# Causal attention on one core: batches written out, value products two items at a time, and the first pass's mask added inside VectorE's maximum

## The diff under test

- The loop over four middle batches is written out in full, like the batches around it.
- In the first pass the mask on the diagonal block was added by a second matrix product (identity x mask). Now VectorE adds it in one `tensor_tensor_reduce`, which writes the masked scores back to PSUM and gives the maximum. The mask has 512 columns, zero but for the last 128.
- The value products come for two items in every eighth beat rather than for one in every fourth; the ring of exponentials has 4 places, not 3.
- The bias of the values was put in by three one-row products. VectorE now adds it as it empties PSUM. The gate's small operations are done once per batch rather than eight times, and GpSimd multiplies the values by the gate. Some slots are moved by a beat or so.

```diff
-AV_LAG, AV_BEAT = 1, 2
-RING = 3
+AV_LAG, AV_BEAT = 2, 2
+RING = 4
...
-            with eng.Fori(2, B - 2) as b:
-                step(b, 0, True)
-                step(b, 1, True)
-            for b, hg in ((B - 2, 0), (B - 2, 1), (B - 1, 0), (B - 1, 1), (B, 0)):
+            for b, hg in [(b, hg) for b in range(2, B) for hg in range(2)] + [(B, 0)]:
                 step(b, hg, False)
...
-                        v.tensor_reduce(m2[:, i, j, c:c + 1], psS[:, n % 3, 0:w], AX.X, ALU.max).then_inc(mx, 1)
+                        if a + w == P * (j + 1):
+                            v.tensor_tensor_reduce(out=psS[:, n % 3, 0:w], in0=psS[:, n % 3, 0:w], in1=mask_qk[:, 512 - w:512], scale=1.0,
+                                                   scalar=-3e38, op0=ALU.add, op1=ALU.max, accum_out=m2[:, i, j, c:c + 1]).then_inc(mx, 1)
+                        else:
+                            v.tensor_reduce(m2[:, i, j, c:c + 1], psS[:, n % 3, 0:w], AX.X, ALU.max).then_inc(mx, 1)
...
-                        o = psM[:, (P + 1) * part:(P + 1) * (part + 1)]
                         tok = P * (2 * t + part)
-                        for c in range(PARTS):
-                            pe.matmul(o, ones_row[:], bvp[:, c, g, :], start=c == 0, stop=False)
+                        C = P if g else P + 1
                         for kt in range(KT):
-                            last = pe.matmul(o, xnT[:, kt, tok:tok + P], wv[:, kt, g, :], start=False, stop=kt == KT - 1)
+                            last = pe.matmul(psM[:, C * part:C * part + C], xnT[:, kt, tok:tok + P], wv[:, kt, g, 0:C],
+                                             start=kt == 0, stop=kt == KT - 1)
...
-                        diag = a + w == P * (j + 1)
-                        last = pe.matmul(psS[:, n % 3, 0:w], qs[g1][0:QK_ROWS, i, P * j:P * j + P],
-                                         ks[g1][0:QK_ROWS, i, a:a + w], start=True, stop=not diag)
-                        if diag:
-                            last = pe.matmul(psS[:, n % 3, w - P:w], ident_b[:], mask_qk[:], start=False, stop=True)
-                        last.then_inc(sc, 1)
+                        pe.matmul(psS[:, n % 3, 0:w], qs[g1][0:QK_ROWS, i, P * j:P * j + P],
+                                  ks[g1][0:QK_ROWS, i, a:a + w], start=True, stop=True).then_inc(sc, 1)
...
-                    if h == AV_BEAT and (f["main"] if m >= AV_LAG else f["tail"]):
-                        pu, pm = item_back(u, m, AV_LAG)
-                        values(pu, pm, hg if m >= AV_LAG else 1 - hg)
+                    if h == AV_BEAT and m % 2 == 1 and (f["main"] if m > AV_LAG else f["tail"]):
+                        for lag in (AV_LAG + 1, AV_LAG):
+                            pu, pm = item_back(u, m, lag)
+                            values(pu, pm, hg if m > AV_LAG else 1 - hg)
...
+                    if f["vals"] and n == VX0_SLOT:
+
+                        need(pool, v_gate, 3 * (b + 2))
+                        need(pool, v_sum, 8 * (b + 1) + 4)
+                        pool.tensor_tensor(vx[0][:, :, :, 0:HD], vx[0][:, :, :, 0:HD],
+                                           gate[:, 3, :].unsqueeze(2).unsqueeze(3).to_broadcast([P, NT, HG, HD]),
+                                           ALU.mult).then_inc(vx_ok[0], 1)
```

More of the change, by code:

```diff
@@ L69, in causal_attention @@
         ident_b = sb("ident_b", [P, P], BF16)
-        mask_qk = sb("mask_qk", [P, P], BF16)
+        mask_qk = sb("mask_qk", [P, 512], BF16)
         mask_kq = sb("mask_kq", [P, P], BF16)
-        ones_row = sb("ones_row", [1, P], BF16)
         wqk = sb("wqk", [P, KT, 2 * H])
         wv = sb("wv", [P, KT, 2, P + 1])
-        bv = sb("bv", [1, 2, P + 1])
-        bvr = sb("bvr", [1, 2, P + 1])
-        bvp = sb("bvp", [1, PARTS, 2, P + 1], BF16)
+        bv = sb("bv", [P, 2, P])
+        bg = sb("bg", [P, 1])
         wo = sb("wo", [P, KT, H])
@@ L111, in causal_attention @@
         vst = sb("vst", [P, NT, P])
-        gate = sb("gate", [P, 4, 2])
+        gate = sb("gate", [P, 4, NT])
         m2 = sb("m2", [P, HG, NT, 2])
@@ L147, in causal_attention @@
         v_gate = sem("v_gate")
-        v_clip = sem("v_clip")
-        v_gated = sem("v_gated")
-        v_cp = sem("v_cp")
+        v_sum = sem("v_sum")
+        vx_ok = [sem(f"vx{g}_ok") for g in range(2)]
         pj_ps = sem("pj_ps")
@@ L186, in causal_attention @@
         FIRST = 3 * KT + 4
-        WEIGHTS = 2 * (2 * KT + 2) + KT + 1 + ROUTES
+        WEIGHTS = 2 * KT + KT + 1 + 1 + KT + 1 + ROUTES
         S_ITEMS = [(j, c, a, w) for j in range(NT) for c, (a, w) in enumerate(s_chunks(j))]
@@ L192, in causal_attention @@
         ITEMS = NQD * NCH
-        M1_SLOT = 6
+        M1_SLOT = 7
         XT_SLOT = (9, 12, 15, 18)
-        PJ_SLOT = {0: (21, 27, 33, 39), 1: (9, 15, 21, 27)}
-        AT_SLOT = (48, 51, 54, 57)
+        PJ_SLOT = {0: (23, 28, 33, 39), 1: (9, 15, 20, 26)}
+        AT_SLOT = (48, 51, 55, 58)
         Y_SLOT = (66, 71, 76, 81)
-        V_SLOT = (36, 41, 46, 51, 65, 70, 75, 80)
-        OT_SLOT = {0: {45: 3, 60: 0, 86: 1, 89: 2}, 1: {33: 3, 56: 0, 62: 1, 85: 2}}
-        M0_SLOT = {0: 63, 1: 59}
+        V_SLOT = (36, 41, 47, 52, 65, 71, 76, 81)
+        GATE_SLOT, VX0_SLOT, VX1_SLOT = 55, 64, 10
+        OT_SLOT = {0: {45: 3, 61: 0, 87: 1, 90: 2}, 1: {32: 3, 55: 0, 61: 1, 85: 2}}
+        M0_SLOT = {0: 63, 1: 58}
         M0_CHAIN = BEATS // 2 + 1
@@ L222, in evac_of @@
             if kind == "v":
-                return v_gated, 8 * (b + 1) + k + 1
+                return v_sum, 8 * (b + 1) + k + 1
             if kind == "xt":
@@ L304, in _ @@
                     sp.dma_start(wv[:, kt, g, 0:P], w_qkvT[rows, 2 * H + P * g:2 * H + P * g + P]).then_inc(w_in, 16)
-                    sp.dma_start(wv[:, kt, g, P:P + 1], w_ent[:, rows].rearrange("a p -> p a")).then_inc(w_in, 16)
-                sp.dma_start(bv[:, g, 0:P], b_qkv[2 * H + P * g:2 * H + P * g + P].rearrange("(a p) -> a p", a=1)).then_inc(w_in, 16)
-                sp.dma_start(bv[:, g, P:P + 1], b_ent.rearrange("(a p) -> a p", a=1)).then_inc(w_in, 16)
+            for kt in range(KT):
+                sp.dma_start(wv[:, kt, 0, P:P + 1], w_ent[:, P * kt:P * kt + P].rearrange("a p -> p a")).then_inc(w_in, 16)
+            sp.dma_start(bv[:].rearrange("p g c -> p (g c)"), b_qkv[2 * H:3 * H].rearrange("(a n) -> a n", a=1).to_broadcast([P, H]))\
+              .then_inc(w_in, 16)
+            sp.dma_start(bg[:], b_ent.rearrange("(a n) -> a n", a=1).to_broadcast([P, 1])).then_inc(w_in, 16)
             for kt in range(KT):
@@ L392, in _ @@
                                    pattern=[[-1, P]], channel_multiplier=1).then_inc(consts, 1)
-            pool.affine_select(out=mask_qk[:], in_=mask_qk[:], compare_op=ALU.is_ge, fill=NEG, base=0,
+            pool.affine_select(out=mask_qk[:, 512 - P:512], in_=mask_qk[:, 512 - P:512], compare_op=ALU.is_ge, fill=NEG, base=0,
                                pattern=[[-1, P]], channel_multiplier=1).then_inc(consts, 1)
@@ L425, in step @@
                         deviations(b + 2)
+                    if f["vals"] and n == VX0_SLOT:
[4 more added lines that the diff above has]
+                                           ALU.mult).then_inc(vx_ok[0], 1)
+                    if f["main"] and hg == 0 and n == VX1_SLOT:
+                        need(pool, v_sum, 8 * (b + 1))
+                        need(pool, av, ITEMS * u)
+                        pool.tensor_tensor(vx[1][:, :, :, 0:HD], vst[:].rearrange("p t (h d) -> p t h d", d=HD),
+                                           gate[:, 3, :].unsqueeze(2).unsqueeze(3).to_broadcast([P, NT, HG, HD]),
+                                           ALU.mult).then_inc(vx_ok[1], 1)
                     if f["proj"] and n - 5 in PJ_SLOT[hg]:
@@ L472, in step @@
                             act.activation(oT[:, c, :], psO[:], ACT.Copy).then_inc(o_cp, 1)
[L473 to L479, removed]
-                        k = V_SLOT.index(n - 2)
[L481 to L486, removed]
+                    if f["vals"] and n - 2 in V_SLOT[0:4]:
+                        k = V_SLOT.index(n - 2)
+                        need(act, v_ps, 8 * (b + 1) + k + 1)
+                        need(act, v_gate, 3 * (b + 1))
+                        need(act, bias_ok, 1)
+                        act.activation(gate[:, 0, 2 * k:2 * k + 2], psM[:, 0:2 * (P + 1)].rearrange("p (t c) -> p t c", t=2)[:, :, P], ACT.Exp, bias=bg[:, 0:1],
+                                       scale=-1.0).then_inc(gate_exp, 1)
                     if f["pre"] and n - 1 in XT_SLOT:
@@ L541, in _ @@
             v.memset(m2[:], -3e38).then_inc(consts_v, 1)
-            v.memset(ones_row[:], 1.0).then_inc(consts_v, 1)
-            v.wait_ge(consts_v, 6)
+            v.wait_ge(consts_v, 5)
+            v.wait_ge(consts, 11)
             def moments(e, t):
@@ L642, in step @@
                         need(v, w_in, 16 * WEIGHTS)
[L643 to L649, removed]
```

(46 more changed lines are left out.)

## What the kernel has to compute

```python
# x: (8, 1024, 256); NH = 16 heads of HD = 16
xn = (x - mu) / sqrt(var + 1e-6) * ln_g + ln_b
q, k, v = split_heads(xn @ w_qkv.T + b_qkv)
scores = einsum('bhqd,bhkd->bhqk', q, k) / sqrt(HD)
scores = where(causal, scores, -inf)
probs = softmax(scores / 0.1, axis=-1)
gate = clip(sigmoid(xn @ w_ent.T + b_ent), 0.1, 2.0)     # one per key
out = einsum('bhqk,bhkd->bhqd', probs * gate, v)
x = layernorm(x + (out @ w_out.T + b_out) * 0.1)
x = layernorm(x + routed_feed_forward(x))
```

## The kernel as it stood

| | |
|---|---|
| median of 3 runs | 2779.27 us (2778.2 to 2781.03) |
| the profiled execution | 2773.91 us, its span 2772.2 us |
| busy share of the span | TensorE 90%, VectorE 66%, ScalarE 54%, GpSimd 22% |
| busy, 330 to 500 us (a batch written out) | TensorE 163.85, VectorE 127.04, ScalarE 108.51 of 170 us |
| busy, 500 to 1220 us (the loop) | TensorE 679.27, VectorE 519.80, ScalarE 446.45 of 720 us |
| granted clock of TensorE in these two | 1.00 and 0.98 |

### Profiler output for the unedited kernel

One profiled execution on the slowest core, in us unless ns is written; L12 is line 12 of the kernel. 1 busy time (PEld: TensorE's weight loads), 2 busy tenths in 40 slices (PEclk: granted clock), 3 DMA queues, 4 the chain that ended last, 5 costly groups with the idle time before them and its releaser, 6 DMA issues. The chain is left out here.

```text
span 2772.2 us, 49225 instructions
## 1 busy us (share of the span) xinstructions
PE 2487.2 (90%) x16171; PEld 1361.9 (49%) x16171; DVE 1835.0 (66%) x4416; ACT 1498.3 (54%) x3327; POOL 613.6 (22%) x547
## 2 busy tenths in 40 slices
PE   1799999999999989999998499999999987999992
PEld 0444454444444445445553266666666654455451
DVE  3677777777776777777671366676666873467674
ACT  1056665665656647666567155666655223555551
POOL 3000020120301202112021222222122135354513
PEclk8689999999999999999999699999999998999996
DMA  3624442534243434424220300000000002233413
GB/s 90 91 52 66 79 80 53 101 63 79 64 70 79 64 63 94 75 44 86 47 52 21 114 16 9 16 16 9 16 14 10 1 10 95 84 81 80 94 41 84
DMA packets 125774, 159.64 MB, mean 58 GB/s; under 512 B 22792, under 2 KB 83509, under 8 KB 125416
## 3 DMA queue, kind: packets, MB, share of 16 engines
q1 hardware_dynamic: 116296, 141.53, 25.0%
q0 software_dynamic: 9216, 14.78, 2.7%
HBM read 105.05 MB, written 61.74 MB: 60 GB/s over the span
## 5 line engine op out<-in xcount | busy, mean ns | idle before, releaser
L621 DVE TENSOR_REDUCE m<-psS 128x1 f32<-128x512 f32 (+3 forms) x1536 | 809.4, 550 | 368.5 <-PE psS L834 287.4
L532 ACT ACTIVATE pf<-psT 128x512 f32<-128x512 f32 (+3 forms) x1536 | 685.6, 491 | 363.8 <-PE psT L846 250.9
L831 PE MATMUL psS<-ks,qs 96*128 96x512 bf16 (+3 forms) x1536 | 516.6, 341 | 46.3 <-DMA ks<-part_scratch 24.3
L843 PE MATMUL psT<-qs,ks 99*128 99x512 bf16 (+3 forms) x1536 | 500.3, 330 | 10.3 <-ACT pf L532 9.4
L813 PE MATMUL psO<-pf,vx 128*32 128x512 f32 (+3 forms) x3072 | 328.5, 500 | 1.3 <-ACT oT L472 0.6
L831 PEld LDWEIGHTS psS<-ks,qs 96*128 96x128 bf16 x1536 | 153.7, 100 | 292.4 <-DVE m L621 160.5
L1440 POOL TENSOR_TENSOR l_pn<-l_pr,l_rs 128x1024 f32<-128x1024 f32 x64 | 121.4, 1898 | 549.1 <-DVE l_rs L1637 549.1
L834 PE MATMUL psS<-mask_qk,ident_b 128*128 128x128 bf16 x1024 | 230.9, 226 | 0.0
L846 PE MATMUL psT<-mask_kq,ident_b 128*128 128x128 bf16 x1024 | 224.6, 221 | 0.0
L843 PEld LDWEIGHTS psT<-qs,ks 99*128 99x128 bf16 x1536 | 151.5, 99 | 124.8 <-ACT pf L532 49.5
L1408 POOL DMA_INDIRECT chosen_scratch<-h_xb,rowT x128 | 128.4, 1003 | 120.9 <-DVE h_xb L1798 77.1
(11 more groups left out here) (258 smaller groups left out, 4141.0 us busy)
## 6 DMA issues: line engine op xcount, KB each, us to landing
qs<-part_scratch SPq DMA_DIRECT2D x192, 128.0 KB, 6.3
ks<-part_scratch SPq DMA_DIRECT2D x192, 128.0 KB, 6.6
part_scratch<-qp SPq DMA_DIRECT2D x16, 768.0 KB, 3.6
part_scratch<-kp SPq DMA_DIRECT2D x16, 768.0 KB, 5.2
xin<-in_L_attn_x_dram SPq DMA_DIRECT2D x8, 1024.0 KB, 9.9
xres<-in_L_attn_x_dram SPq DMA_DIRECT2D x8, 1024.0 KB, 12.1
x_scratch<-xn SPq DMA_DIRECT2D x32, 256.0 KB, 2.2
l_xu<-x_scratch SPq DMA_DIRECT2D x16, 512.0 KB, 3.9
```

Of the source, the lines that this page charges most:

```text
L532: act.activation(pf[:, m % RING, h, 0:w], psT[:, n % 3, 0:w], ACT.Exp, scale=SCALE).then_inc(ex, 1)
L621: v.tensor_reduce(m2[:, i, j, c:c + 1], psS[:, n % 3, 0:w], AX.X, ALU.max).then_inc(mx, 1)
L831: last = pe.matmul(psS[:, n % 3, 0:w], qs[g1][0:QK_ROWS, i, P * j:P * j + P], ks[g1][0:QK_ROWS, i, a:a + w], start=True, stop=not diag)
L843: last = pe.matmul(psT[:, n % 3, 0:w], ks[hg][:, i, P * j:P * j + P], qs[hg][:, i, a:a + w], start=True, stop=not diag)
```

## A guess before measuring

The prediction took TensorE and VectorE together to bound the causal stage, VectorE's bursts becoming TensorE's idle time. It summed 2779 - 31 (loop) - 53 (two thirds of TensorE's 80) + 25 (VectorE) = 2720 us, between 2655 and 2780.

## Measured

New time over old: 0.9512, so faster.

The kernel after takes 2645.07 us (median of 4 runs, 2640.54 to 2646.43) against 2780.15 us before. The ratio is 0.9512, with a 95% interval of 0.9495 to 0.9528.

The account below looks back on a forecast made before the run.

Parts of the forecast that it names:

- The loop: Loop over four middle batches: without it 4 x 7.7 = 31 us go, as looped batches took longer with the same work.
- The bias products: Value projections on TensorE: 384 one-row products of about the mask products' width go, some 22 us.
- The mask products: First pass on TensorE: 1,024 products go, each holding the next back by about 0.06 us, some 58 us.
- VectorE's surplus: Fused maximum on diagonal chunks: about 146 ns more each, 150 us over 1,024; a fifth of the net 125 us visible.
- The value products two at a time: Value products of two items issued together: halves the changes between score and value products, counted as nothing.
- The rest: Small gate operations on VectorE: merging them takes some 25 us off its added load.
- The feared way to slower: Fused operation on VectorE makes two passes: 0.4 us per diagonal chunk, 400 us, time about 2950 us; slower by over 0.2%: 0.12.

## Looking back

### Why the prediction was wrong

The main cause of the gain: TensorE's queue lost work that other engines' time hardly covered, above all the one-row bias products of the values. With them put back alone, as products of zeros, the kernel took 2693.1 us against 2645.1: 48 of the 135 us. The loop was the second, 34 us. The direction was forecast rightly, and that TensorE's queue counts for more than VectorE. The sizes were not, and VectorE's price was added up from durations that overlap.

- **The loop, 31 us.** Right. With the loop written out in the kernel before and nothing else, the time fell from 2777.9 to 2744.1 us, 34 us.
- **The bias products, 22 us, of which two thirds were to count, 15 us.** This is the step that failed most: 48 us were measured. The count was right (384), but the price was borrowed from the mask product, 0.06 us. In the trace with the bias products three of them hold the next product back by 0.27 us, with a gap ahead of them. Over a batch each half projection (the products for the values of 128 tokens, with three bias products ahead) costs 0.32 us more, 0.107 us a bias product. The discount of a third was wrong here too: at a value projection that both traces show, VectorE and ScalarE wait for TensorE (idle for 0.94 and 0.97 us with the products, 0.53 and 0.56 without), and of the 0.41 us by which that spot got longer 0.32 arrive in the batch's time. That makes 5.1 us a batch, some 37 us over the stage. The other 11 us lie in the opening. About 5 of them would be the first batch's own half projections at the same price (an estimate); for the rest the one thing seen is the granted clock, 0.53 and 0.50 in two stretches of 20 us, against 0.87 and 0.64 without the products.

  The Trainium skill, "TensorE: Matmul & The Clock Gate", section "LDWEIGHTS (loading the stationary operand)", says that the weight load's time goes by the columns, not by the rows of the contraction. The trace with the bias products agrees: the loads of one row by 128 columns took 95 ns in the mean, and those of 96 rows by 128 columns 99 ns. A product of one row isn't a small one.
- **The mask products, 58 us, of which two thirds were to count, 39 us.** The sum on TensorE was right, and the share too high. With the products back and VectorE's fused operation (mask added and maximum taken in one) kept, the kernel took 2672.9 us: 28 us, about a half. They stand among the score products, where TensorE often waits for VectorE or ScalarE anyway.
- **VectorE's surplus, 146 ns a chunk, 150 us in all, and a fifth of it as price, 30 us.** This step failed in its mechanism. The neighbour's two durations, the operation and the read of its accumulator, were added up, and the same sum on the fused operation gives 153 ns. But in the kernel after the read starts together with the next operation: from start to start a fused maximum of 512 columns took 0.60 us, and a plain one just ahead of it 0.61. In 640 us of the stage VectorE's busy time rose by 14 us for some 500 chunks, not by 77. The neighbour showed it too: in the trace before (start, duration in us), the next operation starts 0.32 us after it, and not 0.43.

```profile
2142.47 0.35 DVE L1642 TENSOR_SCALAR_CACHE_REDUCE r_hit<-r_scr,r_cand 128x128 f32<-128x128 f32 x1
2142.75 0.08 DVE L1642 DVE_READ_ACCUMULATOR r_hit<-r_scr,r_cand 128x1 f32 x1
2142.79 1.22 DVE L1625 TENSOR_REDUCE l_nmax<-l_psS 128x8 f32<-128x1024 f32 x1
```

  With the mask on TensorE in both, the plain maximum took 2661.3 us and the fused one 2672.9, 12 us. Whether these come from the little extra time or from the maximum's later end (0.60 + 0.14 = 0.74 us after the start, against 0.69) wasn't separated. The move of the mask as a whole was worth 16 us, where 39 - 30 = 9 were forecast. That is near by luck: one term was 11 us too high and the other 18.

  The Trainium skill, "VectorE: DVE Perf Modes", section "Two Vector instructions with no wait between them", says that an operation which writes out its accumulator is two instructions, the main one and a read. The trace shows that pair, the read at 140 ns.
- **The value products two at a time, counted as nothing.** One item at a time, with the lag and ring of before, took 2653.9 us: 9 us were missed.
- **The rest (merged gate operations, GpSimd's multiplication, slots)**, seen only as 25 us off VectorE's load, 5 us of price, is worth 8 us: what remains after undoing the bias products, the mask and the pairing is 2735.9 us, against 2744.1 for the kernel before with its loop written out. These 8 us come from the opening; a full batch is no shorter for it (173.2 against 172.4 us).
- **The sum.** 34 + 48 + 28 - 12 + 9 + 8 = 115 us. The remaining 20 us are almost all what the three parts do together: undone in one run they cost 91 us, one by one 73. Which pair of them does it wasn't tried.

The feared way to slower, a fused operation in two passes, was refuted: at 512 columns the operation took 696 ns, against 684 for the plain maximum, before the read of its accumulator.

### What to carry to other kernels

Price a small product by its own rows, the distance from its start to the next product's, and not by a product of the same width elsewhere: here three one-row products in a row held the next one back by 0.09 us each, with a gap ahead, and a mask product between score products by 0.06. Then read what the other engines do at that spot. Where they stand idle and wait for TensorE, the product counts nearly in full; where TensorE itself waits within a beat or two, about half. And take start to start on VectorE too: 153 ns more in durations were hardly more time, as the accumulator's read runs beside the next operation.

### What was not expected of the hardware

- In the opening, the same stretch ran at a granted clock of 0.87 and 0.64 without the one-row products, and at 0.53 and 0.50 with them, though TensorE was busier with them (19.45 and 18.42 of 20 us, against 16.30 and 14.96). Part of that busy share is the lower clock's own doing: in the trace with the products, the four products of a half projection take 0.71 us at 100.66 us and 1.23 us at 101.85, once the clock has fallen. Whether the one-row products themselves hold it down, or something that they shift, was not separated.
- The loop cost 34 us in four turns, 8.5 us a turn. Between the turns TensorE stood still with no releaser, for 3.15, 3.44 and 3.38 us, 10 us in all. And its clock fell in five stretches of the loop:

```profile
674.65 0.28 PE L831 MATMUL psS<-ks,qs 96*128 96x128 bf16 x1 [3.15 <-issue]
...
640.00:650.00 10.00, 10.00 (x55) 4.81 (x54) 6.05 (x19) 3.84 (x8) 0.00 (x0) 0.66 0.01 4
670.00:680.00 10.00, 6.82 (x55) 3.31 (x56) 5.37 (x15) 4.06 (x10) 0.00 (x0) 0.83 0.71 108
850.00:860.00 10.00, 6.56 (x50) 3.10 (x54) 5.43 (x15) 4.03 (x10) 0.00 (x0) 0.83 0.76 111
1030.00:1040.00 10.00, 6.62 (x44) 3.22 (x37) 4.72 (x14) 3.40 (x8) 0.00 (x0) 0.66 0.78 112
1180.00:1190.00 10.00, 8.66 (x45) 4.36 (x42) 6.44 (x19) 4.24 (x9) 0.00 (x0) 0.66 0.05 8
```

  The first line is one of the stops (start, duration). The others are stretches of 10 us, with the granted clock as the third number from the right; in the kernel with its loop written out its mean from 500 to 1180 us is 1.00. Together they lack 0.34 + 0.17 + 0.17 + 0.34 + 0.34 of 10 us, at most 14 us of TensorE's time. Three of them follow the stops between the turns, two don't. Stops and clock make up to 24 of the 34 us (an estimate); the remainder wasn't found.
- The read of the accumulator behind the fused maximum took 140 ns, against 83 ns behind a scalar operation with an accumulated result in the kernel before, and it starts together with the next operation.
